# The shared expert's last 64 columns as one block, with two tiles on each half of the partitions

## The chip, the cores and the metric

One core of one Trainium2 chip. The time is the device time of one execution in microseconds; for the kernel before it is the median of three runs.

## What is computed

A transformer layer on 2 x 1024 tokens of width 256: modulated layer norm, a chunked linear attention with decay, a second modulated norm, then a mixture of 16 experts (4 for each token, inner width 176) plus a shared expert of inner width 704 that every token goes through. Only the shared expert is touched:

```python
def _silu_mul(gu, inter):
    return jax.nn.silu(gu[:, :inter]) * gu[:, inter:]
shared = _silu_mul(x @ shared_gate_up.T, SI) @ shared_down.T      # SI = 704, width 256
shared = shared * jax.nn.sigmoid(x @ shared_gate_vec.T)
...
return (shared + sparse).reshape(orig_shape)
```

## The kernel before

One program, each engine with an instruction stream of its own, ordered by semaphores that are written by hand. P is 128, and the 2048 tokens are NT = 16 tiles of 128.

The shared expert is done in four steps q = 0 to 3 of four tiles (512 tokens). Its 704 inner columns are padded with zeros to SM = 6 blocks of 128, so the sixth block has 64 real columns. For step q and block m:
- TensorE, `shared_hidden`: two half blocks, gate (g = 0) and up (g = 1), each 2 multiplies over the 256 input rows, 128 columns of `ws_gu` stationary, 512 tokens of `h2T` moving. The trace has two records for an fp32 multiply, so 4 for a half block. Gate goes to bank 0 or 2, up to bank 1 or 3, by the parity of m;
- ScalarE: `silu_shared` (gate to `s_silu`) and `copy_shared` (up to `s_up`), both double buffered;
- GpSimd: `shared_mult`, the product into `s_hid[:, m, :]`;
- TensorE, `shared_out` and `shared_down`: for each of the four tiles 6 multiplies over the blocks (12 records of 128x256), accumulated in one bank. Tiles 0 and 1 do their first five blocks before the wait for the sixth. In steps 0 and 1 tiles 2 and 3 use the same two banks again and wait for ScalarE, which scales the result into `acc`; in steps 2 and 3 (`late`) all four have banks, and VectorE takes the result.

Where this stands in the program:
- Attention runs as a software pipeline (`for s in range(NT + 8)`); its order of calls is fixed by hand on each engine. Step 0's twelve half blocks fill the pipeline's drain (`hidden_fill(k, i)`, i = 0 to 11).
- Then routing: TensorE counts tokens (`count_tokens`), VectorE computes slots and builds 128 one-hot tables (L1029, L1030), TensorE multiplies them (`place_tokens`, L1404). Between these, TensorE does `shared_out(0)` and the half blocks of step 1's blocks 0 to 3, then blocks 4 and 5 and `shared_out(1)`.
- Then 79 expert jobs of 128 rows (L1450 to L1475 on TensorE). For each, GpSimd issues a gather of rows (L708) and a scatter of results (L713). The first four gathers come after GpSimd's last `shared_mult` of step 1.
- Step 2's block 0 stands between the last jobs. Then the late steps: TensorE does blocks 1 to 5 of step 2, block 0 of step 3, `shared_out(2)`, blocks 1 to 5 of step 3, `shared_out(3)`. GpSimd alternates `shared_mult(q, m)` with loads of the experts' results (L737, table `loads`), of which most wait for a result of VectorE first. VectorE sums the four experts' rows of a late and an early tile at a time (L1083 to L1086), finishes the four early tiles, then takes the four late tiles out of the banks (L1106, L1092, L1094), in each late step.

Loads: `sp.dma_start` on SP's queue, in program order, `ws_gu` and `ws_d` at L360 and L361, the experts' weights at L362, and the stores of hidden rows at L365 behind them.

## Time and profile before

| | |
|---|---|
| median of 3 runs | 538.66 us (537.77 to 539.45) |
| profiled execution | 537.64 us, its span 535.8 us |
| TensorE busy | 503.4 us, 94% |
| GpSimd, VectorE, ScalarE busy | 328.9, 305.8, 208.5 us |
| gate and up records (L1344) | 192 of 128x512, 86.6 us |
| down records (L1411) | of which 72 into `o_bank`, 21.6 us |
| multiplies of the shared expert on GpSimd (L680) | 24, 30.6 us, 1279 ns each |

Busy time of TensorE counts each record to a modelled end, and records overlap: the 596 ns that the page gives for one of 128x512 are longer than the distance from one to the next, which the chain of waits and the timeline show. The profile names engines PE (TensorE), PEld (its weight loads), DVE (VectorE), ACT (ScalarE), POOL (GpSimd). The chain of waits is followed back from the last instruction. A time in brackets behind an instruction is its engine's idle time before it, with what ended it; "issue" stands for nothing that the profile shows.

### The profile page before, as it was taken

How to read it: one execution, taken by the hardware profiler on the slowest of the kernel's cores; microseconds unless marked ns; L12 is line 12 of the kernel's file. 1: busy time of each engine (PE TensorE's matmuls, PEld its weight loads, DVE VectorE, ACT ScalarE, POOL GpSimd, SP SyncE). 2: the span in 40 equal slices, each digit the busy share in tenths (PEclk: the TensorE clock that was granted, in tenths of full speed). 3: DMA queues.
4: the chain of work that ended last, by engine and by line, in shares of the span. 5: the costliest groups of instructions: out<-in, count | busy, mean ns of one | idle time of the engine just before them, and what ended most of it. 6: DMA issues, size and time to landing. Idle time of an engine off the chain costs nothing.

```text
span 535.8 us, 9744 instructions
## 1 busy us (share of the span) xinstructions
PE 503.4 (94%) x2794; PEld 333.4 (62%) x2794; DVE 305.8 (57%) x882; ACT 208.5 (39%) x544; POOL 328.9 (61%) x342
## 2 busy tenths in 40 slices
PE   4998999999997987989999999999999999999947
PEld 3455666666664545745777777777777677547426
DVE  1489999998999345995122222232222222059897
ACT  2364665555643331242333334334343333330210
POOL 2336988787886452024477777777777777553350
PEclk9999999999999997999999999999999999999968
DMA  9991000000000005600233333333333333166451
GB/s 272 377 396 36 11 12 21 12 11 21 11 12 22 10 20 111 117 0 10 70 98 99 109 100 102 106 99 109 99 101 106 103 104 99 51 186 213 150 177 59
DMA packets 29222, 51.19 MB, mean 96 GB/s; under 512 B 5931, under 2 KB 21179, under 8 KB 29051
## 3 DMA queue, kind: packets, MB, share of 16 engines
q0 software_dynamic: 9888, 29.11, 17.3%
q1 hardware_dynamic: 17355, 18.86, 11.5%
q10 hardware_dynamic: 1936, 2.65, 1.6%
q8 instruction: 26, 0.43, 0.3%
q14 instruction: 17, 0.14, 0.1%
HBM read 36.06 MB, written 14.55 MB: 94 GB/s over the span
## 4 chain that ended last, share of the span: by engine, by line
PE 71%; DVE 14%; issue 6%; POOL 5%; DMA 3%; ACT 1%; SPq 0%; DVEq 0%; POOLq 0%
PE score_bank L1457 16%; PE score_bank L1344 10%; PE o_bank L1475 6%; PE y_bank L1475 5%; PE x_bank L1175 5%; PE v_bank L1189 4%; DVE row_hot L1029 3%; PE score_bank L1450 3%; PE o_bank L1244 2%; PE score_bank L1218 2%; PE y_bank L1305 2%; PE o_bank L1411 2%; DVE blk_hot L1030 2%; PE y_bank L1411 2%; PE v_bank L1466 1%
## 5 line engine op out<-in xcount | busy, mean ns | idle before, releaser
L1057 DVE TENSOR_TENSOR hid<-sg,score_bank 128x176 f32<-128x176 f32 x79 | 26.7, 337 | 155.0 <-ACT sg L572 155.0
L1457 PE MATMUL score_bank<-w_gu,xeT 128*128 x316 | 106.8, 460 | 0.5 <-ACT xeT L568 0.5
L713 POOL DMA_INDIRECT y_rows<-ys,choice_of x79 | 78.1, 989 | 30.0 <-issue 20.7
L708 POOL DMA_INDIRECT xg<-h_rows,token_of x79 | 76.8, 973 | 28.4 <-issue 23.3
L1344 PE MATMUL score_bank<-h2T,ws_gu 128*128 128x512 f32 x192 | 86.6, 596 | 1.7 <-issue 1.7
L1457 PEld LDWEIGHTS score_bank<-w_gu,xeT 128*128 128x128 f32 x316 | 53.7, 190 | 17.5 <-issue 0.7
L648 POOL TENSOR_TENSOR rms<-ss_eps,half_neg 128x16 f32<-128x16 f32 x16 | 46.6, 2911 | 20.4 <-DVE ss_eps L878 20.2
L1344 PEld LDWEIGHTS score_bank<-h2T,ws_gu 128*128 128x128 f32 x192 | 35.3, 190 | 38.1 <-issue 37.7
L680 POOL TENSOR_TENSOR s_hid<-s_silu,s_up 128x512 f32<-128x512 f32 x24 | 30.6, 1279 | 43.3 <-ACT s_up L519 43.1
L572 ACT ACTIVATE sg<-score_bank 128x176 f32<-128x176 f32 x79 | 25.1, 318 | 58.0 <-PE score_bank L1457 58.0
L1475 PE MATMUL o_bank<-w_d,hidT 88*128 x160 | 41.2, 379 | 0.0
L1475 PE MATMUL y_bank<-w_d,hidT 88*128 x156 | 40.1, 379 | 0.0
L839 DVE TENSOR_TENSOR probs_all<-score_bank,decay_t 128x512 f32<-128x512 f32 x64 | 39.6, 680 | 0.0
L1175 PE MATMUL x_bank<-w_qk,hT 128*128 128x512 f32 x64 | 32.0, 624 | 0.6 <-ACT hT L425 0.6
L513 ACT ACTIVATE s_silu<-score_bank 128x512 f32<-128x512 f32 x24 | 14.3, 597 | 46.6 <-PE score_bank L1344 40.2
L630 POOL TENSOR_TENSOR rope_b<-qk,rope_t 128x256 f32<-128x256 f32 x16 | 17.8, 1110 | 21.7 <-ACT qk L434 21.6
L1450 PE MATMUL score_bank<-ident,xg 128*128 128x128 f32 x158 | 30.5, 275 | 0.4 <-DMA xg<-h_rows,token_of 0.2
L568 ACT COPY xeT<-score_bank 128x256 f32<-128x256 f32 x79 | 29.6, 376 | 1.4 <-PE score_bank L1450 0.5
L1189 PE MATMUL v_bank<-w_vg,hT 128*128 128x512 f32 x64 | 30.1, 593 | 0.0
L1411 PE MATMUL o_bank<-ws_d,s_hid 128*128 128x256 f32 x72 | 21.6, 452 | 7.9 <-issue 7.2
L1475 PEld LDWEIGHTS o_bank<-w_d,hidT 88*128 88x128 f32 x160 | 27.2, 190 | 2.3
L1450 PEld LDWEIGHTS score_bank<-ident,xg 128*128 128x128 f32 x158 | 21.5, 141 | 10.1 <-DMA xg<-h_rows,token_of 3.0
(179 smaller groups left out, 917.6 us busy)
## 6 DMA issues: line engine op xcount, KB each, us to landing
y<-y_rows POOLq DMA_DIRECT2D x16, 512.0 KB, 4.9
w_gu<-in_expert_gu SPq DMA_DIRECT2D x1, 5632.0 KB
w_d<-in_expert_d SPq DMA_DIRECT2D x1, 2816.0 KB
h_rows<-h SPq DMA_DIRECT2D x16, 128.0 KB, 1.7
out_rows<-result SPq DMA_DIRECT2D x16, 128.0 KB, 1.7
ws_gu<-in_shared_gu SPq DMA_DIRECT2D x1, 1536.0 KB, 11.0
x_all<-in_x SPq DMA_DIRECT2D x2, 640.0 KB, 9.3
xg<-h_rows,token_of POOLq DMA_INDIRECT x79, 2.8
```

The costliest lines, as they stand in the source:

```text
L648: pool.tensor_tensor(rms[k % B][:, :], ss_eps[k % B][:, :], half_neg[:, :], ALU.pow).then_inc(rms_done, 1)
L680: pool.tensor_tensor(s_hid[:, m, :], s_silu[m % 2][:, :], s_up[m % 2][:, :], ALU.mult).then_inc(s_hid_done, 1)
L708: pool.indirect_dma_start(xg[s % 4][:, :], None, h2_rows, bass.IndirectOffsetOnAxis(ap=token_of[:, s:s + 1], axis=0)).then_inc(gathered[s ...
L713: pool.indirect_dma_start(y_rows, bass.IndirectOffsetOnAxis(ap=choice_of[:, s:s + 1], axis=0), ys[s % 4][:, :], None).then_inc(y_stored[s ...
L839: dve.tensor_tensor(probs[k % B][:, g], score_bank[g][:, :, :], decay_t[:, g, :, :], ALU.mult).then_inc(probs_done, 1)
L1175: last = pe.matmul(x_bank[:, :], hT[k % B][:, c, :], w_qk[:, c, :], start=(c == 0), stop=(c == KC - 1))
L1189: last = pe.matmul(v_bank[:, :], hT[k % B][:, c, :], w_vg[:, c, :], start=(c == 0), stop=(c == KC - 1))
L1344: last = pe.matmul(bank[2 * (m % 2) + g], ws_gu[:, k, g, m * P:(m + 1) * P], h2T[:, k, q * 512:(q + 1) * 512], start=(k == 0), stop=(k == ...
L1411: last = pe.matmul(down_bank(q, t), s_hid[:, m, t * P:(t + 1) * P], ws_d[:, m, :], start=(m == 0), stop=(m == SM - 1))
L1450: last = pe.transpose(bank[u % 2][:, k * P:(k + 1) * P], xg[u][:, k * P:(k + 1) * P], ident[:, :])
L1457: last = pe.matmul(bank[2 + (u + 1) % 2][:, 0:2 * I_E], xeT[(u + 1) % 2][:, k, :], w_gu_flat[:, bass.ds(e * (KC * 2 * I_E) + k * 2 * I_E, ...
L1475: last = pe.matmul(bank[6 + (u + 1) % 2][:, 0:D], hidT[(u + 1) % 2][:, h, :], w_d_flat[:, bass.ds(e * (2 * D) + h * D, D)], start=(h == 0) ...
```

## The change

The last 64 gate and 64 up columns become one block of 128 columns. Its product has gate in partitions 0 to 63 and up in 64 to 127 of one bank. ScalarE moves them so that tiles 0 and 2 of the step lie in partitions 0 to 63 of `s_silu`, `s_up` and `s_hid`, tiles 1 and 3 in 64 to 127; GpSimd's multiply of this block is half as long. The last 64 rows of the down weights are loaded twice, into either half, and the last down product of a tile contracts 64 rows, of the half that its tile lies in. In `shared_out` these last products are now issued in pairs: tiles 0 and 1 after the wait, tiles 2 and 3 after both have done their five whole blocks. The loads of the shared weights are seven instead of two and leave the padding out.

```diff
+SF = SI // P
+ST = SI - SF * P
-        ws_gu = sb("ws_gu", [P, KC, 2, SM * P])
+        ws_gu = sb("ws_gu", [P, KC, 2, SF * P])
+        ws_gu_tail = sb("ws_gu_tail", [P, KC, 2, ST])
...
+            for k in range(KC):
+                sp.dma_start(ws_gu[:, k, :, :], shared_cols[:, k, :, 0:SF * P]).then_inc(ws_in, 16)
+                sp.dma_start(ws_gu_tail[:, k, :, :], shared_cols[:, k, :, SF * P:SI]).then_inc(ws_in, 16)
+            sp.dma_start(ws_d[:, 0:SF, :], shared_d[0:SF * P, :].rearrange("(m p) n -> p m n", p=P)).then_inc(ws_in, 16)
+            for i in range(2):
+                sp.dma_start(ws_d[ST * i:ST * (i + 1), SF, :], shared_d[SF * P:SI, :]).then_inc(ws_in, 16)
...
# silu_shared (copy_shared alike, from tail[ST:2 * ST] into s_up)
+                if m < SF:
+                    act.activation(s_silu[m % 2][:, :], bank[2 * (m % 2)], ACT.Silu).then_inc(s_silu_done, 1)
+                else:
+                    tail = bank[2 * (m % 2)].rearrange("p (i j t) -> p i j t", j=2, t=P)
+                    for j in range(2):
+                        last = act.activation(s_silu[m % 2][ST * j:ST * (j + 1), 0:2 * P].rearrange("p (i t) -> p i t", t=P), tail[0:ST, :, j, :], ACT.Silu)
+                    last.then_inc(s_silu_done, 1)
...
# shared_mult
+                n = 4 * P if m < SF else 2 * P
+                pool.tensor_tensor(s_hid[:, m, 0:n], s_silu[m % 2][:, 0:n], s_up[m % 2][:, 0:n], ALU.mult).then_inc(s_hid_done, 1)
...
# shared_hidden
+                if m == SF:
+                    at_least(pe, s_silu_done, i - 1)
+                    if 0 in halves:
+                        for k in range(KC):
+                            last = pe.matmul(bank[2 * (m % 2)], ws_gu_tail[:, k, :, :].rearrange("p s n -> p (s n)"), h2T[:, k, q * 512:(q + 1) * 512],
+                                             start=(k == 0), stop=(k == KC - 1))
+                        last.then_inc(s_gu_ready, 2)
+                    return
...
+                    if m == 1:
+                        at_least(pe, s_up_done, i - 1)
...
-                    pe.wait_ge(ws_in, 16 * 2)
+                    pe.wait_ge(ws_in, 16 * 7)
...
+            def shared_down(q, t):
+                for m in range(SF):
+                    pe.matmul(down_bank(q, t), s_hid[:, m, t * P:(t + 1) * P], ws_d[:, m, :], start=(m == 0), stop=False)
+
+            def shared_down_tail(q, t):
+                rows = slice(ST * (t % 2), ST * (t % 2 + 1))
+                pe.matmul(down_bank(q, t), s_hid[rows, SF, t // 2 * P:(t // 2 + 1) * P], ws_d[rows, SF, :],
+                          start=False, stop=True).then_inc(s_y_ready, 1)
...
                 for t in range(2):
-                    shared_down(q, t, [SM - 1])
+                    shared_down_tail(q, t)
                 for t in range(2, SHARED_T):
                     y_bank_free(q, t)
-                    shared_down(q, t, range(SM))
+                    shared_down(q, t)
+                for t in range(2, SHARED_T):
+                    shared_down_tail(q, t)
```

## Rows read from the trace of the kernel before

**Rows 1.** The page, part 2: the TensorE clock granted in 40 slices, in tenths.

```profile
PEclk9999999999999997999999999999999999999968
```

**Rows 2.** The chain of waits in order of time: start, length in us, what.

```profile
200.36 3.43 PE score_bank L1344 x8
...
242.71 6.94 PE score_bank L1344 x16
...
249.65 2.16 PE o_bank L1411 x10
...
511.73 7.19 issue
...
518.92 4.61 PE o_bank L1411 x10
```

**Rows 3.** Timeline, TensorE's last table product: start, length, engine, line, operation, [idle before].

```profile
242.39 0.33 PE L1404 MATMUL x_bank<-blk_hot,row_hot 128*128 128x79 bf16 x4 [0.72 <-DVE blk_hot L1030]
```

**Rows 4.** Timeline, GpSimd in the job loop.

```profile
400.00 0.97 POOL L708 DMA_INDIRECT xg<-h_rows,token_of  x1 [0.30 <-issue]
...
401.28 0.99 POOL L713 DMA_INDIRECT y_rows<-ys,choice_of  x1 [0.30 <-issue]
```

**Rows 5.** The chain again, 168 to 180 us: products on part of the array.

```profile
169.44 1.07 PE score_bank L1218 x16
...
176.89 0.64 PE o_bank L1241 x4
```

**Rows 6.** Timeline, 202 to 207 us.

```profile
202.15 0.73 POOL L673 TENSOR_TENSOR h<-h_scaled,mod_rows 128x256 f32<-128x256 f32 x1
...
202.83 1.27 POOL L680 TENSOR_TENSOR s_hid<-s_silu,s_up 128x512 f32<-128x512 f32 x1
...
204.19 0.17 DVE L917 COPY logits<-y_bank 128x17 f32<-128x17 f32 x1 [3.20 <-PE y_bank L1336]
...
204.56 1.27 POOL L680 TENSOR_TENSOR s_hid<-s_silu,s_up 128x512 f32<-128x512 f32 x1 [0.46 <-ACT s_up L519]
...
204.90 0.95 DVE L935 CAST choice<-top_i 128x4 f32<-128x4 uint32 x1
...
206.39 0.17 DVE L917 COPY logits<-y_bank 128x17 f32<-128x17 f32 x1
```

**Rows 7.** Timeline, 246 to 262 us, before the first job.

```profile
246.99 1.27 POOL L680 TENSOR_TENSOR s_hid<-s_silu,s_up 128x512 f32<-128x512 f32 x1 [3.44 <-ACT s_up L519]
...
254.44 0.47 ACT L591 ACTIVATE acc<-o_bank,shared_gate 128x256 f32<-128x256 f32 x1 [4.16 <-PE o_bank L1411]
...
254.97 2.86 PE L1411 MATMUL o_bank<-ws_d,s_hid 128*128 128x256 f32 x12
...
261.33 1.45 PE L1457 MATMUL score_bank<-w_gu,xeT 128*128 x4 [0.48 <-ACT xeT L568]
```

**Rows 8.** Timeline, VectorE and GpSimd, 485 to 500 us.

```profile
485.94 2.56 DVE L1085 SCALAR_TENSOR_TENSOR xg<-y,weight,xg 128x256 f32<-128x256 f32 x1
...
486.92 1.28 POOL L680 TENSOR_TENSOR s_hid<-s_silu,s_up 128x512 f32<-128x512 f32 x1
...
498.82 0.47 DVE L1106 SCALAR_TENSOR_TENSOR total<-y_bank,shared_gate,xg 128x256 f32<-128x256 f32 x1
...
499.33 0.99 DVE L1092 TENSOR_TENSOR total_g<-total,mod_rows 128x256 f32<-128x256 f32 x1
```

**Rows 9.** Timeline, the end.

```profile
529.67 0.48 DVE L1106 SCALAR_TENSOR_TENSOR total<-x_bank,shared_gate,xg 128x256 f32<-128x256 f32 x1
...
532.26 0.48 DVE L1106 SCALAR_TENSOR_TENSOR total<-v_bank,shared_gate,xg 128x256 f32<-128x256 f32 x1 [1.19 <-PE v_bank L1411]
...
533.24 0.42 DVE L1094 TENSOR_TENSOR result<-total_g,x_all 128x256 f32<-128x256 f32 x1
```

**Rows 10.** Stretches of 1 us: busy time of each engine, then PEclk, DMA.

```profile
514.00:515.00 1.00, 0.00 (x0) 0.00 (x0) 0.72 (x3) 0.00 (x0) 0.22 (x1) 0.58 0.00 0
...
524.00:525.00 1.00, 1.00 (x5) 0.83 (x5) 1.00 (x4) 0.00 (x0) 0.00 (x0) 0.80 0.29 99
```

More of the change, by code:

```diff
@@ L359, in _ @@
             sp.dma_start(w_r[:, :, :], router_w.rearrange("(k p) e -> p k e", p=P)).then_inc(w_r_in, 16)
-            sp.dma_start(ws_gu[:, :, :, :], shared_gu.rearrange("(k p) s n -> p k s n", p=P)).then_inc(ws_in, 16)
-            sp.dma_start(ws_d[:, :, :], shared_d.rearrange("(m p) n -> p m n", p=P)).then_inc(ws_in, 16)
+            shared_cols = shared_gu.rearrange("(k p) s n -> p k s n", p=P)
+            for k in range(KC):
[4 more added lines that the diff above has]
+                sp.dma_start(ws_d[ST * i:ST * (i + 1), SF, :], shared_d[SF * P:SI, :]).then_inc(ws_in, 16)
             sp.dma_start(w_gu[:, :, :, :], expert_gu.rearrange("e (k p) n -> p e k n", p=P)).then_inc(w_e_in, 16)
@@ L512, in silu_shared @@
                     act.wait_ge(rot_done, NT)
-                act.activation(s_silu[m % 2][:, :], bank[2 * (m % 2)], ACT.Silu).then_inc(s_silu_done, 1)
+                if m < SF:
[5 more added lines that the diff above has]
+                    last.then_inc(s_silu_done, 1)
             def copy_shared(q, m):
@@ L518, in copy_shared @@
                 at_least(act, s_hid_done, i - 1)
-                act.copy(s_up[m % 2][:, :], bank[2 * (m % 2) + 1]).then_inc(s_up_done, 1)
+                if m < SF:
+                    act.copy(s_up[m % 2][:, :], bank[2 * (m % 2) + 1]).then_inc(s_up_done, 1)
+                else:
+                    tail = bank[2 * (m % 2)].rearrange("p (i j t) -> p i j t", j=2, t=P)
+                    for j in range(2):
+                        last = act.copy(s_up[m % 2][ST * j:ST * (j + 1), 0:2 * P].rearrange("p (i t) -> p i t", t=P), tail[ST:2 * ST, :, j, :])
+                    last.then_inc(s_up_done, 1)
             def silu_fill(k, m):
@@ L679, in shared_mult @@
                 pool.wait_ge(s_up_done, q * SM + m + 1)
-                pool.tensor_tensor(s_hid[:, m, :], s_silu[m % 2][:, :], s_up[m % 2][:, :], ALU.mult).then_inc(s_hid_done, 1)
+                n = 4 * P if m < SF else 2 * P
+                pool.tensor_tensor(s_hid[:, m, 0:n], s_silu[m % 2][:, 0:n], s_up[m % 2][:, 0:n], ALU.mult).then_inc(s_hid_done, 1)
             def mult_fill(k, m):
@@ L1407, in place_tokens @@
                     last.then_inc(tokens_ready, 1)
-            def shared_down(q, t, parts):
-                for m in parts:
-                    last = pe.matmul(down_bank(q, t), s_hid[:, m, t * P:(t + 1) * P], ws_d[:, m, :],
-                                     start=(m == 0), stop=(m == SM - 1))
-                if parts[-1] == SM - 1:
-                    last.then_inc(s_y_ready, 1)
+            def shared_down(q, t):
[5 more added lines that the diff above has]
+                          start=False, stop=True).then_inc(s_y_ready, 1)
             def shared_out(q):
@@ L1421, in shared_out @@
                     y_bank_free(q, t)
-                    shared_down(q, t, range(SM - 1))
+                    shared_down(q, t)
                 pe.wait_ge(s_hid_done, (q + 1) * SM)
                 for t in range(2):
-                    shared_down(q, t, [SM - 1])
+                    shared_down_tail(q, t)
                 for t in range(2, SHARED_T):
                     y_bank_free(q, t)
-                    shared_down(q, t, range(SM))
+                    shared_down(q, t)
+                for t in range(2, SHARED_T):
+                    shared_down_tail(q, t)
             def y_bank_free(q, t):
```

## The prediction

> **What bounds the kernel now.** I read the page's clock row first, then the chain of waits in order of time, then the timeline around each piece of the shared expert, to see which engine is late there.
>
> TensorE is granted full speed in nearly all of the span; the low slices lie in the routing (200 to 220 us) and at the end [rows 1]. The time is not one TensorE bound. The chain changes hands, and the shared expert sits in five places on it [rows 2]:
> - the drain of the attention pipeline (173 to 204 us) ends on eight records of the sixth block of step 0 (halves 10 and 11). A record of 128x512 takes 3.43 / 8 = 0.43 us, a half block (4 records) 1.72 us;
> - from 215 to 242 us VectorE builds the one-hot tables and TensorE's fills wait for it (0.72 us before the last table product) [rows 3];
> - from 242.7 to 260.4 us TensorE runs blocks 4 and 5 of step 1 (16 records, 6.94 us) and step 1's down products, and the job loop starts behind it;
> - the job loop is GpSimd's: gather and scatter follow each other with 0.30 us of issue and no wait, 2.57 us a job [rows 4]. It keeps its length and moves with its start;
> - from 474 us VectorE's sums set the pace, and GpSimd, which waits for their results before it loads the next rows, holds TensorE: 7.19 us idle before step 3's down products at 518.92 [rows 2].
>
> **What the change takes away.** Each step of the shared expert loses one half block: 4 x 1.72 = 6.9 us of TensorE. Each step's last down product contracts 64 rows instead of 128, in pairs on different halves of the array. Where the trace has a product on part of the rows (16 records on 32 rows, 256 columns each) it takes 1.07 us [rows 5], against 16 x 0.216 = 3.5 us one after the other (0.216 is 2.16 / 10, from the down product of 249.65 [rows 2]), so the parts do run at once; a pair may save up to 0.43 us. The gate-and-up multiply of the last block on GpSimd falls from 1.27 us to the 0.73 us of a 128x256 row [rows 6]. ScalarE gets four instructions for two; at no more than the 0.47 us of a 128x256 row [rows 7] that is 1.9 us for 1.2.
>
> **Place 1, the drain.** Half 11 goes, so the logits of tile 14 come 1.72 us earlier, at 202.47 instead of 204.19. But tile 15's input leaves GpSimd only at 202.15 + 0.73 = 202.88 [rows 6], so its transpose starts at about 203.1, its copy waits for ScalarE's four small instructions (until about 203.5), and its logits come at about 204.9 instead of 206.39: 1.5 us. VectorE has its own hurdle. The cast of tile 14's choice took 0.95 us because the multiply of 204.56 was running; it ends with it [rows 6]. After the change the cast comes at 203.2, under the multiply of 202.83, which ends at 204.10, and the short multiply follows at once until 204.85. Operations with two SBUF inputs also wait for GpSimd: at 498.82 the one that reads a PSUM bank took 0.47 us, the next one, all from SBUF, 0.99 us under the same multiply [rows 8]. The one-hot of tile 14 has two SBUF inputs, so I let it wait: logits 15 at 205.3, gain 1.1. Bounds 1.0 and 1.7; I take 1.2. The Trainium skill, "SBUF — State Buffer", "Who interferes with whom", has this as a lock that is held for a whole instruction by whoever comes first; by that page alone the one-hot waits and the gain is 1.1, without the lock it would be 1.5.
>
> **Place 2, the tables.** VectorE's chain keeps its length (the four multiplies over it are whole blocks). TensorE waits for it three times near the end, 0.41, 1.16 and 0.72 us (the last [rows 3]): 2.3 us to spare. Nothing gained, nothing lost.
>
> **Place 3, before the jobs.** Block 4 runs as before; its multiply ends at 246.99 + 1.27 = 248.26 [rows 7]. Half 11 of step 1 was the cover for it: the down products started at 249.65 [rows 2]. Without it TensorE is free at 247.9 and waits for the multiply until 248.3. So of 1.72 us only 1.3 arrive. The first pair saves nothing: the third tile needs the bank that ScalarE empties from 254.44 on, after the first tail, and starts at 254.97, whatever the second tail does [rows 7]. The second pair saves nothing either: both tiles are now ready together, so ScalarE's two copies of up to 0.47 us stand one behind the other before the first job's copy. At a change of the array's shape I charge 0.2 us, from four full records of 128 columns (0.108 each, half of 0.216) between two groups on part of the columns, which took 0.64 instead of 0.43 [rows 5]: none to two on the path. Gain 0.9 to 1.4, I take 1.15. The gathers start after the short last multiply, at about 250.2, and have landed long before 259, so they don't take over. The Trainium skill, "TensorEngine Tiling (Array Packing)", "Key Properties", says that changing the tiling mode drains the engine, which speaks against this change; with that charge on every pair the four tails of a step save nothing (0.43 against two switches of 0.2).
>
> **Place 4, VectorE's sums.** At 485.94 a sum took 2.56 us, since GpSimd issued loads and then ran the multiply of step 2's last block (486.92, 1.28 us) [rows 8]. The multiply shrinks by 0.55 and VectorE resumes by that much earlier. TensorE's saved 1.7 us of step 2, and of step 3, go into its idle 7.19 us, which becomes about 10: nothing. Bounds 0.3 and 0.7; I take 0.55.
>
> **Place 5, the end, a loss.** Step 3's down products still start when GpSimd has done block 4, which hangs on VectorE. The last multiply has 7 us of cover, so neither ScalarE's four instructions nor its own shortening counts. But the order is new. Before: tile 2 whole, then tile 3 whole, so VectorE handles tile 2 from 529.67 while TensorE works until 532.24, and only tile 3's three operations (532.26 to 533.24 + 0.42 = 533.66, 1.40 us) stand behind [rows 9]. After: both tails at the very end. With as many records one after the other as now, tile 3's tail ends at 532.24 and tile 2's 0.43 earlier, at 531.81; VectorE then needs 1.40 for each, a little less for the first since they overlap: about 534.55, a loss of 0.9. With both pairs run at once (0.86 less) and no switch it is 0.5, with three switches of 0.2 it is 1.1. I take 0.9.
>
> **Left out at nothing.** The loads: seven issues for two on SP's queue, each about 0.45 us, delay only the expert weights' load behind them (needed at 260 us) and the stores of hidden rows (after 50 us). Bytes fall by 0.13 MB, 512 packets of 256 bytes are new. Block 1's added wait is for copies long done. The first fill at 173.5 waits for the loads 130 us after they land. ScalarE is idle most of the time in every stage.
>
> **Sum.** 1.2 + 1.15 + 0.55 - 0.9 = 2.0 us. The profiled execution took 537.64 us, 1.84 outside its span of 535.8; it would become 535.6. The median of the three runs, 538.66, lies 1.0 higher, and the same difference gives 536.7. What a measurement here can tell from no change is about 0.3%, 1.6 us.
>
> **Rivals.**
> A, the early stages pay in full (0.22): the one-hot is not held, no switch costs anything, pairs overlap: 1.6 + 1.5 + 0.65 - 0.5 = 3.3, so 535.4. For it: the 1.07 us of the row groups. Against: the GpSimd input at 202.88 and the 0.99 us row.
> B, the gains are nibbled (0.30): 1.0 + 0.9 + 0.3 - 1.15 = 1.05, so 537.6. One switch more in the first job, or the clock coming back later in the tables' stage than TensorE's 2.3 us allow, is enough. Here too belongs that the halves of the array don't run at once; that costs under 0.4 us, as it is hardly on the path.
> C, slower (0.05), the clock at the end: it is at 0.58 in the microsecond from 514, 2.6 us after TensorE stopped, and at 0.80 from 524, 5.3 us after it resumed [rows 10]. The first ten records of the end took 4.61 us instead of 2.16 for it. TensorE's idle stretch now grows to 10 us. If its clock came back later, each microsecond of delay would cost half a microsecond. To turn my gain of 2.0 into a loss of 1.6 it must come back 7.2 us later, so only at the end: 540.3. The same wake-up time after 204 us speaks against it.
> D (0.03): the loads' small packets hold the attention's inputs before 40 us, where the DMA engines are full: 0.5 to 1.5 us given back, no change.
>
> **Chances and range.** My forecast 0.40, with gains of 1.6 to 2.7 (536.0 to 537.0). Faster by over 0.3%: 0.40 + 0.22 = 0.62. Within: 0.30 + 0.03 = 0.33. Slower: 0.05. The range takes in A with half a microsecond below for an early clock return and a full overlap, and B with D on top: 534.4 to 538.4.
>
> **What would show it.** Logits of the last tile 1.1 to 1.5 us earlier; the cast again stretched. TensorE idle 0.4 us before step 1's down products. First job's product 2.2 to 2.6 us earlier than 261.33 [rows 7]. Job loop of the same length. The idle stretch before the end near 10 us. Two VectorE tiles after TensorE's last product instead of one. I would be wrong if the job loop's start doesn't move, if its length does, or if TensorE's clock falls in a new place.

## The result and the profile after

| | before | after |
|---|---|---|
| median (range, runs) | 538.52 us (536.37 to 539.45, 11) | 535.29 us (534.5 to 537.89, 11) |
| profiled execution, its span | 537.64, 535.8 us | 535.01, 533.2 us |

The kernel after is faster: ratio 0.9954, 95% interval 0.9934 to 0.9973, which is 2.5 us with 1.5 to 3.6 around it. The medians lie 3.2 us apart, inside that interval. The profiled executions differ by 2.63 us. The forecast was 2.0 us, 536.7 with a range of 534.4 to 538.4.

First the page of the kernel after: busy time by engine, and the granted clock in 40 slices. 

```profile
PE 494.5 (93%) x2778; PEld 325.8 (61%) x2778; DVE 305.1 (57%) x882; ACT 209.2 (39%) x552; POOL 326.5 (61%) x342
...
PEclk9999999999999997999999999999999999999968
```

The clock row is that of [rows 1], digit for digit. TensorE's busy time fell by 9 us and the span by 2.6. Where the rest stayed is read from the chain of waits of the kernel after (start, length, what), in order of time:

```profile
200.24 1.72 PE score_bank L1366 x4
...
507.14 8.75 issue
515.90 4.44 PE o_bank L1442 x10
```

The drain now ends on four records instead of eight. The idle stretch before step 3's down products is 8.75 us instead of 7.19 [rows 2]: there 1.6 us of the two saved late half blocks (3.4 us) went. Another 1.2 went into step 2's down products, ahead of which TensorE now waits 0.55 and 0.98 us for GpSimd's multiplies and waited 0.34 before.

To place the difference I cut both spans at the same events and took the length of each stretch from the timelines. In the right columns stand the second profiles of both kernels, taken by experiments below.

| stretch, us | before | after | before again | after again |
|---|---|---|---|---|
| start to step 0's first half block | 173.50 | 173.39 | 174.34 | 173.62 |
| to the next attention product | 1.79 | 1.79 | 3.48 | 3.23 |
| place 1, to the count of tokens | 32.58 | 31.25 | 32.58 | 31.25 |
| place 2, to the last table product | 34.52 | 34.54 | 33.70 | 34.50 |
| place 3, to the first job's product | 18.94 | 18.18 | 18.94 | 18.18 |
| jobs, to GpSimd's first load of results | 207.07 | 206.93 | 206.88 | 207.29 |
| place 4, to its last such load | 46.38 | 45.68 | 46.50 | 45.84 |
| place 5, to TensorE's last end | 17.44 | 16.52 | 17.38 | 16.07 |
| and to VectorE's last result | 1.44 | 2.75 | 1.45 | 2.75 |
| to the end | 2.14 | 2.17 | 2.15 | 2.17 |
| span | 535.8 | 533.2 | 537.4 | 534.9 |

Places 1, 3 and 4 bring 1.33, 0.76 and 0.70 us in one pair of profiles, 1.33, 0.76 and 0.66 in the other; place 5 costs 0.39 and nothing. The first, second, fourth and sixth line differ between executions of one kernel, by up to 1.7 us, which is taken up at the end.

**Place 1.** Timeline of the kernel after, 202 to 205 us:

```profile
202.36 0.17 DVE L938 COPY logits<-y_bank 128x17 f32<-128x17 f32 x1 [1.48 <-PE y_bank L1357]
...
203.06 0.94 DVE L956 CAST choice<-top_i 128x4 f32<-128x4 uint32 x1
...
204.03 0.70 DVE L964 TENSOR_TENSOR onehot<-iota_f,choice 128x64 bf16<-128x64 f32 x1
...
204.28 0.60 PE L1357 MATMUL y_bank<-w_r,h2T 128*128 128x32 f32 x4 [0.97 <-ACT h2T L512]
...
204.95 0.17 DVE L938 COPY logits<-y_bank 128x17 f32<-128x17 f32 x1
```

Tile 14's logits come at 202.36, before at 204.19, those of tile 15 at 204.95 instead of 206.39 [rows 6]. The cast is stretched as before, and the one-hot behind it takes 0.70 us under the short multiply. But the router's product ends at 204.88, when the one-hot is done too: both paths arrive together. Tile 15's logits are 1.44 us earlier; 0.11 of that is the earlier start, and 1.33 is place 1.

**Place 3.** First a line from the timeline of the kernel before. It gives the true start of the down products; the 249.65 of [rows 2] is where the chain ends the record ahead of them, whose modelled length of 0.59 us is longer than its 0.43 on the path.

```profile
249.49 2.32 PE L1411 MATMUL o_bank<-ws_d,s_hid 128*128 128x256 f32 x10
```

Timeline of the kernel after, 246 to 260 us:

```profile
246.89 2.43 PE L1442 MATMUL o_bank<-ws_d,s_hid 128*128 128x256 f32 x10 [0.36 <-POOL s_hid L701]
...
249.15 2.32 PE L1442 MATMUL y_bank<-ws_d,s_hid 128*128 128x256 f32 x10
...
251.40 0.48 PE L1446 MATMUL o_bank<-ws_d,s_hid 64*128 64x256 f32 x1
...
251.41 0.48 PE L1446 MATMUL y_bank<-ws_d,s_hid 64*128 64x256 f32 x1
...
251.72 0.38 PE L1446 MATMUL o_bank<-ws_d,s_hid 64*128 64x256 f32 x1
...
252.14 0.47 ACT L611 ACTIVATE acc<-o_bank,shared_gate 128x256 f32<-128x256 f32 x1 [4.04 <-PE y_bank L1446]
...
252.66 2.43 PE L1442 MATMUL o_bank<-ws_d,s_hid 128*128 128x256 f32 x10 [0.56 <-ACT acc L611]
...
257.81 0.66 PE L1485 MATMUL score_bank<-ident,xg 128*128 128x128 f32 x4
...
257.91 0.47 ACT L611 ACTIVATE acc<-o_bank,shared_gate 128x256 f32<-128x256 f32 x1 [4.94 <-PE y_bank L1446]
...
258.64 0.65 ACT L588 COPY xeT<-score_bank 128x256 f32<-128x256 f32 x2
...
259.15 1.15 PE L1492 MATMUL score_bank<-w_gu,xeT 128*128 x3 [0.68 <-ACT xeT L588]
```

TensorE waited 0.36 us for block 4's multiply. The tails of a pair do run at once: their first records start at 251.40 and 251.41, the second ones 0.32 later. From the last full record's end (249.15 + 10 x 0.2165 = 251.31) to the pair's end (251.72 + 0.21) are 0.62 us, where four full records take 0.87. The second pair, with the change back to the whole array behind it, takes 0.73: the fourth tile's ten full records start at 254.92 and end at 257.08, and the job's first product starts at 257.81. The third tile then waits 0.56 us for ScalarE, and at 257.91 ScalarE's copies of both tiles stand ahead of the job's copy.

**Place 4.** Timeline of the kernel after, 483 to 490 us:

```profile
483.67 0.95 DVE L1106 SCALAR_TENSOR_TENSOR xg<-y,weight,xg 128x256 f32<-128x256 f32 x1
...
484.60 0.99 POOL L701 TENSOR_TENSOR s_hid<-s_silu,s_up 128x256 f32<-128x256 f32 x1
489.04 0.35 DVE L1104 TENSOR_SCALAR xg<-y,weight 128x256 f32<-128x256 f32 x1 [1.06 <-DMA y<-y_rows]
...
493.97 3.69 DVE L1115 TENSOR_TENSOR result<-total_g,x_all 128x256 f32<-128x256 f32 x1
```

And of the kernel before, the write of the same result and two later ones:

```profile
496.42 2.48 DVE L1094 TENSOR_TENSOR result<-total_g,x_all 128x256 f32<-128x256 f32 x1
...
502.02 0.43 DVE L1094 TENSOR_TENSOR result<-total_g,x_all 128x256 f32<-128x256 f32 x1 [0.39 <-DMA out_rows<-result]
...
504.19 0.42 DVE L1094 TENSOR_TENSOR result<-total_g,x_all 128x256 f32<-128x256 f32 x1 [0.89 <-DMA out_rows<-result]
```

The sum that took 2.56 us before [rows 8] takes 0.95, another one 0.94; the multiply is itself stretched to 0.99. VectorE gains 1.1 us, and spends 1.06 of it in a wait for rows at 489.04. Later the write of a result takes 3.69 us instead of 2.48, and the product behind it 0.42 instead of the 0.99 of [rows 8], which is 0.64 lost. What is gained is 1.28 us of waits for stores of results, at 502.02 and 504.19.

**Place 5.** Timeline of the kernel after, the end:

```profile
520.18 2.32 PE L1442 MATMUL y_bank<-ws_d,s_hid 128*128 128x256 f32 x10
...
527.58 0.48 PE L1446 MATMUL x_bank<-ws_d,s_hid 64*128 64x256 f32 x1
...
527.58 0.48 PE L1446 MATMUL v_bank<-ws_d,s_hid 64*128 64x256 f32 x1
...
528.31 0.48 DVE L1127 SCALAR_TENSOR_TENSOR total<-x_bank,shared_gate,xg 128x256 f32<-128x256 f32 x1 [2.27 <-PE v_bank L1446]
...
530.60 0.43 DVE L1115 TENSOR_TENSOR result<-total_g,x_all 128x256 f32<-128x256 f32 x1
```

Two VectorE tiles now stand behind TensorE's last product, one before [rows 9], as predicted.

### The profile page after: what moved, and what is told of

Its sections match the earlier page's. It is cut to its first block, busy times and chain, and to the rows that moved or that the text cites. A ratio compares the mean times of both kernels' runs of the same rounds, so it can differ in the third digit from the quotient of the medians.

```text
span 533.2 us, 9731 instructions
## 1 busy us (share of the span) xinstructions
PE 494.5 (93%) x2778; PEld 325.8 (61%) x2778; DVE 305.1 (57%) x882; ACT 209.2 (39%) x552; POOL 326.5 (61%) x342
## 4 chain that ended last, share of the span: by engine, by line
PE 72%; DVE 14%; issue 5%; POOL 4%; DMA 3%; ACT 1%; SPq 0%; DVEq 0%; POOLq 0%
PE score_bank L1492 17%; PE score_bank L1375 8%; PE y_bank L1510 6%; PE o_bank L1510 6%; PE x_bank L1196 5%; PE v_bank L1210 4%; PE score_bank L1485 3%; DVE row_hot L1050 3%; PE o_bank L1265 2%; PE score_bank L1239 2%; PE y_bank L1326 2%; DVE blk_hot L1051 2%; PE o_bank L1442 2%; PE x_bank L1501 2%; PE v_bank L1501 1%
## 5 line engine op out<-in xcount | busy, mean ns | idle before, releaser
L1375 PE MATMUL score_bank<-h2T,ws_gu 128*128 128x512 f32 x160 | 73.1, 598 | 1.7 <-issue 1.7
L701 POOL TENSOR_TENSOR s_hid<-s_silu,s_up 128x512 f32<-128x512 f32 (+1 forms) x24 | 28.5, 1195 | 42.2 <-ACT s_up L534 40.1
L1375 PEld LDWEIGHTS score_bank<-h2T,ws_gu 128*128 128x128 f32 x160 | 29.1, 190 | 31.4 <-issue 31.2
L1442 PE MATMUL o_bank<-ws_d,s_hid 128*128 128x256 f32 x60 | 18.6, 470 | 10.8 <-issue 8.8
L1510 PEld LDWEIGHTS y_bank<-w_d,hidT 88*128 88x128 f32 x156 | 26.5, 190 | 2.1
```

Source lines behind the costliest of these rows:

```text
L1375: last = pe.matmul(bank[2 * (m % 2) + g], ws_gu[:, k, g, m * P:(m + 1) * P], h2T[:, k, q * 512:(q + 1) * 512], start=(k == 0), stop=(k == ...
L1442: pe.matmul(down_bank(q, t), s_hid[:, m, t * P:(t + 1) * P], ws_d[:, m, :], start=(m == 0), stop=False)
L1510: last = pe.matmul(bank[6 + (u + 1) % 2][:, 0:D], hidT[(u + 1) % 2][:, h, :], w_d_flat[:, bass.ds(e * (2 * D) + h * D, D)], start=(h == 0) ...
```

## The experiments

Each kernel is the one after with one edit, unless it says otherwise. Ratios, with their 95% interval, are to the kernel before measured beside each; a median is not to be compared with one of another experiment, as each group had its own measurement of before (538.47 us for 1 to 4, 538.73 for 5 to 8, 538.67 for 9 to 12).

**1. The half block put back.** The unread up half of the last block is computed again, so that TensorE works as long as before; all the rest is the change.

```diff
                         last.then_inc(s_gu_ready, 2)
+                    if 1 in halves:
+                        at_least(pe, s_up_done, i - 1)
+                        for k in range(KC):
+                            pe.matmul(bank[2 * (m % 2) + 1], ws_gu_tail[:, k, :, :].rearrange("p s n -> p (s n)"), h2T[:, k, q * 512:(q + 1) * 512],
+                                      start=(k == 0), stop=(k == KC - 1))
                     return
```

> The changed kernel with the half block put back as idle work: after the last block's four records, TensorE runs four more of the same size into the bank that the up half used, and nobody reads them. All else stays changed. Theory (only the drain and the stage before the jobs pay for TensorE's work): the last tile's logits come 1.3 us later again and the first job's product another 0.8 to 1.3 us later, the late steps don't move, so 2.1 to 2.6 us over the changed kernel. Rival (every half block is on the path): 4 x 1.72 = 6.9 us over it. Rival (none is): 0.

Measured: 539.54 us against 538.47, ratio 1.0026 (1.0007 to 1.0045); span 537.4. Place 1 is 32.58 again, exactly as before; place 3 is 19.27, 0.33 longer than before; place 4 is 46.85. So without the saved half block the rest of the change gives nothing at places 1 and 3, and costs 0.33 us at place 3, from the tails in pairs and ScalarE's part together; the kernel as a whole is then a little slower than before. Over the kernel after it is 3.9 us by the ratios and 4.2 by the spans, where 2.1 to 2.6 were expected: 1.33 and 1.09 are places 1 and 3, and 1.17 is place 4, which was not to move.

**2. The multiply at full length.**

```diff
-                n = 4 * P if m < SF else 2 * P
+                n = 4 * P
```

> The changed kernel with GpSimd's multiply of the last block at the full 512 columns; the upper half of its output is not used. Theory (VectorE's operations with two SBUF inputs and its casts stand still under such a multiply): in the drain the one-hot of tile 14 ends 0.5 us later and pushes the last logits by 0.3 to 0.5 us, in the late steps VectorE's sums lose 0.3 to 0.6 us at step 2's last block, and nothing changes at the end; together 0.6 to 1.1 us over the changed kernel. Rival (the multiply's length is hidden): within 0.2 us, with the same distances between VectorE's operations.

Measured: 537.11 us, ratio 0.997 (0.9953 to 0.9987); span 535.4. Place 1 is 31.93, 0.68 more than after: timeline of this kernel,

```profile
202.43 0.22 DVE L964 TENSOR_TENSOR onehot<-iota_f,choice 128x64 bf16<-128x64 f32 x1
...
204.94 2.48 POOL L701 TENSOR_TENSOR s_hid<-s_silu,s_up 128x512 f32<-128x512 f32 x2
...
205.30 0.93 DVE L956 CAST choice<-top_i 128x4 f32<-128x4 uint32 x1
...
206.26 1.24 DVE L964 TENSOR_TENSOR onehot<-iota_f,choice 128x64 bf16<-128x64 f32 x1
...
207.71 0.16 DVE L938 COPY logits<-y_bank 128x17 f32<-128x17 f32 x1
```

At 205.30 and 206.26 the cast and the one-hot each last to the end of one of the two multiplies, and the logits wait for them. So the short multiply gives half of place 1, once the half block is saved. The Trainium skill, "SBUF — State Buffer", "Who interferes with whom", has an exclusive lock, for which an instruction of VectorE with two inputs in SBUF contends with one of GpSimd that reads SBUF, and which the prediction weighed; the trace agrees, with 1.24 us for the one-hot that took 0.22 at 202.43, with no multiply beside it. Place 4 is 45.52, no longer than with the short multiply, though its sum takes 2.56 us again:

```profile
486.26 2.56 DVE L1106 SCALAR_TENSOR_TENSOR xg<-y,weight,xg 128x256 f32<-128x256 f32 x1
```

So the multiply's length is not what shortened place 4, and that half of the expectation missed.

**3. Each late tail right after its tile.** For tiles 2 and 3 of the late steps the old order.

```diff
                 for t in range(2, SHARED_T):
                     y_bank_free(q, t)
                     shared_down(q, t)
+                    if q >= EARLY:
+                        shared_down_tail(q, t)
                 for t in range(2, SHARED_T):
-                    shared_down_tail(q, t)
+                    if q < EARLY:
+                        shared_down_tail(q, t)
```

> The changed kernel, but in steps 2 and 3 tile 2 gets its last product before tile 3's down products begin, as before the change; in steps 0 and 1 the pairs stay. Theory (the order of the last products costs VectorE's whole handling of tile 2 at the end): TensorE ends 0.6 to 0.9 us later, since the second pair no longer runs at once, but only one tile's three operations (1.40 us) stand behind it instead of two (2.69 us): 0.4 to 0.7 us under the changed kernel at the end, nothing elsewhere. Rival (the order is free): the end gets 0.6 to 0.9 us longer.

Measured: 536.35 us, ratio 0.9966 (0.9951 to 0.998); span 532.5. Timeline of this kernel:

```profile
519.99 2.32 PE L1442 MATMUL y_bank<-ws_d,s_hid 128*128 128x256 f32 x10
...
528.21 0.70 PE L1446 MATMUL v_bank<-ws_d,s_hid 64*128 64x256 f32 x2
```

From TensorE's last end to the last result there are 1.43 us again instead of 2.75. TensorE in turn needs 8.92 us from the second tile on (519.99 to 528.91) where the kernel after needs 8.10 (520.18 to 528.28), both at full clock: 0.82 more, since the tails of tiles 2 and 3 no longer share the array. That leaves 0.5 for the old order, and the expectation held. From the last load to the last result it is 18.83 us, 0.44 less than in the first profile of the kernel after. The second profile of that kernel has 18.82 all the same, since TensorE's clock came back about 0.9 us sooner in it than in the first, and its first ten records took 3.98 us instead of 4.44. The ratios, whose intervals overlap, don't tell the two orders apart.

**4. Step 3's down products by block, not by tile.** The 40 full records start behind the multiplies of blocks 0 to 2, then 3, then 4, over all four tiles.

```diff
-            def shared_down(q, t):
-                for m in range(SF):
+            def shared_down(q, t, blocks=range(SF)):
+                for m in blocks:
...
+                if q == SHARED_STEPS - 1:
+                    for blocks in (range(0, 3), range(3, 4), range(4, 5)):
+                        pe.wait_ge(s_hid_done, q * SM + blocks[-1] + 1)
+                        for t in range(SHARED_T):
+                            if blocks[0] == 0:
+                                y_bank_free(q, t)
+                            shared_down(q, t, blocks)
+                    pe.wait_ge(s_hid_done, (q + 1) * SM)
+                    for t in range(SHARED_T):
+                        shared_down_tail(q, t)
+                    return
```

> The changed kernel, but step 3's down products are spread over the time in which TensorE waits for GpSimd: blocks 0 to 2 of all four tiles as soon as block 2 is multiplied, then block 3, then block 4, then the four last products. Theory (TensorE idles 8.75 us there because the multiplies of blocks 3 and 4 stand behind loads that wait for VectorE, and loses its clock by it): TensorE is done within 4 us of block 4's multiply, at full clock, and VectorE becomes the bound: four tiles at 1.31 us after its last early tile, about 2.2 us under the changed kernel. Rival (TensorE's extra reads or the bank order delay something): less than 1 us.

Measured: 532.79 us, ratio 0.991 (0.9881 to 0.9939); span 531.0, the shortest of all. Timeline of this kernel, the end:

```profile
519.20 0.38 PE L1446 MATMUL v_bank<-ws_d,s_hid 64*128 64x256 f32 x1
...
523.48 0.48 DVE L1127 SCALAR_TENSOR_TENSOR total<-o_bank,shared_gate,xg 128x256 f32<-128x256 f32 x1
...
528.39 0.42 DVE L1115 TENSOR_TENSOR result<-total_g,x_all 128x256 f32<-128x256 f32 x1
```

TensorE is done at 519.6, and VectorE takes the four tiles in one run from 523.48. The end is then VectorE's alone.

**5. The kernel after again**, for a second profile.

> The changed kernel once more, beside the others, to see which of its stages move from execution to execution. Theory: the stages between the first fill and the first job, and the job loop, keep their length within 0.1 us, if TensorE keeps its clock when it starts the fills at 173 us (in one other kernel it did not, and the four records took 3.60 us instead of 1.96); the late steps vary by up to 1.3 us with waits for the stores of results, and the end by up to 1 us with the moment at which the clock comes back. Rival: the stages I read as the change's gain move by a microsecond by themselves.

Measured: 536.88 us against 538.73, ratio 0.9958 (0.9938 to 0.9979); its profile stands in the table above.

**6. The half block put back in the late steps only** (experiment 1 with `if q >= EARLY:`).

> The changed kernel with the idle half block put back in steps 2 and 3 only. Theory (TensorE waits for GpSimd there, so its half blocks are free): nothing before the late steps moves, TensorE's idle time before step 3's down products gets 3.4 us shorter at most, and the kernel stays within 0.5 us of the changed one; the waits for stores of results that the padded kernel showed in this stage come and go by themselves. Rival (the late half blocks are on the path after all): 1.2 us or more over the changed kernel.

Measured: 536.77 us, ratio 0.9966 (0.9944 to 0.9988); span 532.9. Place 4 is 45.81, place 5 19.24 in all, the idle stretch 7.2 us instead of 8.75. The late half blocks cost nothing.

**7. TensorE kept busy before the last wait.** Sixteen unread records ahead of step 3's down products.

```diff
+                if q == SHARED_STEPS - 1:
+                    pe.wait_ge(s_up_done, q * SM + 4)
+                    for i in range(4):
+                        for k in range(KC):
+                            pe.matmul(bank[3], ws_gu[:, k, 1, 0:P], h2T[:, k, q * 512:(q + 1) * 512],
+                                      start=(k == 0), stop=(k == KC - 1))
                 pe.wait_ge(s_hid_done, (q + 1) * SM - 1)
```

> The changed kernel with 16 idle records of 128x512 (6.9 us of TensorE) in its wait before step 3's down products, into a bank that is free; nobody reads them. Theory (the end is slow because the clock fell in the wait of 8.75 us): granted clock 1.00 throughout, the first ten down records take 2.2 us instead of 4.44, TensorE ends 2.2 us earlier; VectorE's last early tile is then the next bound, and the kernel gains 1.5 to 2.3 us. Rival (the clock is not what holds the end): 0, or slower by what the records delay.

Measured: 536.82 us (532.9 to 537.57), ratio 0.9939 (0.9906 to 0.9972); span 535.1. The records ran from 509.20 to 516.2, TensorE was idle for 1.9 us, and the clock fell all the same. Stretches of 1 us of this kernel (busy time of each engine, then PEclk, DMA):

```profile
516.00:517.00 1.00, 0.23 (x1) 0.00 (x0) 1.00 (x1) 0.07 (x1) 1.00 (x2) 1.00 0.60 213
...
518.00:519.00 1.00, 0.89 (x3) 0.71 (x4) 1.00 (x4) 0.46 (x2) 0.44 (x2) 0.68 0.88 307
```

The expectation missed in this profile; experiment 10 closes the gap. Two of the seven executions took 532.9 and 533.05 us, with a mean clock of 0.994 and 0.997 for the 0.984 of the profiled one. No profile shows where theirs held.

**8. Down products by block in every step**: experiment 4, and in steps 0 to 2 blocks 0 to 3 of tiles 0 and 1 before the wait for block 4.

> The changed kernel with step 3's down products spread over the wait, as in the split kernel before, and in the other steps the first two tiles' down products of blocks 0 to 3 before the wait for block 4's multiply. Theory (before the jobs TensorE waits 0.36 us for that multiply and starts cold behind it): the first job's product comes 0.4 to 0.6 us earlier than in the split kernel, which stood at 2.2 us under the changed one; together 2.6 to 2.8 us under it. Rival: ScalarE's copies before the first job hold it, and nothing is added.

Measured: 534.36 us (531.55 to 534.6), ratio 0.9898 (0.9863 to 0.9934); span 532.4. Place 3 is 17.54, 0.64 less than after: with eight records each of tiles 0 and 1 to do first, block 4's multiply is no longer waited for.

**9. The kernel before again**, for a second profile.

> The kernel before once more, for a second profile. What is asked: whether 46.38 us between GpSimd's first and last load of the experts' results (late steps) is a property of the kernel or of one execution. If the shorter multiply brings the 0.70 us (the prediction's step, place 4), this profile shows 46.2 to 46.5 again and VectorE's sum stretched to about 2.5 us. If it is waits for result stores and for rows to land that differ from one execution to the next, it shows 45.5 to 46.2, with waits on stores below the 1.28 us (0.39 + 0.89) of the first profile. The stretches before 242 us are to repeat: 32.6, 34.5, 18.9. Time 538.5.

Measured: 538.09 us against 538.67, ratio 0.9994 (0.9977 to 1.0011). Place 4 is 46.50, with waits for stores of 0.64 and 0.76 us. Timeline of this profile:

```profile
503.79 0.42 DVE L1094 TENSOR_TENSOR result<-total_g,x_all 128x256 f32<-128x256 f32 x1 [0.64 <-DMA out_rows<-result]
...
505.83 0.43 DVE L1094 TENSOR_TENSOR result<-total_g,x_all 128x256 f32<-128x256 f32 x1 [0.76 <-DMA out_rows<-result]
```

These are the signs that the expectation gave for the shorter multiply. Experiment 2, which has the long multiply and a short place 4, rules that out, and a third possibility is left that the expectation had not named: these waits are a property of the kernel before, but not of its multiply.

**10. Twenty unread records instead of sixteen** (`range(5)` in experiment 7).

> The kernel after with 20 unread records of 128x512 ahead of step 3's down products (16 in the experiment before, which left TensorE idle for 1.9 us, and its clock fell all the same). 20 records run from 509.2 to about 517.9, so that no idle is left before the wait ends at 518. Theory (the fall of the clock follows the idle time, however short): clock 1.00 throughout, first ten down records 2.2 instead of 4.1 to 4.4, TensorE's last end 1.8 to 2.2 us earlier; the time gains 0.5 to 1.5, since VectorE's twelve operations on the late tiles then follow at their own pace. Rival (the 512-column records count too little, or the clock falls on its own schedule): 0.50 again for some microseconds, first ten records over 4. The records themselves may push the wait's end out by up to 0.5 us if they end late.

Measured: 534.91 us (534.62 to 535.03) against 538.67, ratio 0.9928 (0.9911 to 0.9944); span 533.2. Timeline of TensorE in this kernel:

```profile
509.01 8.75 PE L1456 MATMUL score_bank<-h2T,ws_gu 128*128 128x512 f32 x20
517.94 2.43 PE L1442 MATMUL o_bank<-ws_d,s_hid 128*128 128x256 f32 x10 [0.18 <-POOL s_hid L701]
```

Only 0.18 us of idleness is left. A stretch of 1 us of the same kernel (columns as above):

```profile
518.00:519.00 1.00, 1.00 (x5) 0.90 (x6) 1.00 (x3) 0.29 (x1) 0.57 (x1) 1.00 0.80 270
```

The clock stays at full speed, here and in the next ten microseconds. The first ten down records take 2.43 us instead of 4.44, and from the last load to the last result it takes 17.21 us, where the two profiles of the kernel after have 19.27 and 18.82 and experiment 7 has 18.89. So 1.6 to 2.05 us is what the fall of the clock costs the kernel after at the end.

**11. The kernel before with only its down products by block** (experiment 4's split, with block 5 as a fourth part).

> The kernel before, without the change, with step 3's down products split by block over all four tiles (blocks 0 to 2, then 3, then 4, then 5, each behind GpSimd's multiply of that block). In the kernel after the same split brought 3.6 us on the medians (536.4 to 532.8). If that gain is independent of the change, it brings 3 to 4 us here, 535.0: as much as the whole change. If it needs the change (TensorE's saved half blocks, which left it idle 1.6 us longer ahead of these products), it brings 1.6 less, 536.8. TensorE's last end then lies 5 to 8 us ahead of VectorE's last result.

Measured: 536.56 us, ratio 0.9972 (0.9953 to 0.9991); span 533.5. From the last load to the last result it takes 17.06 us, for 18.88 without the split; in the kernel after the split brings 19.27 down to 16.91. With the second profile of the kernel after, 18.82, it is 1.9 there. Both end on VectorE's sums, so the split stands beside the change and does not need it. The median by itself, 536.56, is what the expectation had for a split that needs the change (536.8); its 3.6 us came from two medians measured apart, and the profiles give 1.8 here and 1.9 to 2.4 there.

**12. The kernel before with its loads split into eight**, the padding still loaded.

```diff
-            sp.dma_start(ws_gu[:, :, :, :], shared_gu.rearrange("(k p) s n -> p k s n", p=P)).then_inc(ws_in, 16)
+            for k in range(KC):
+                sp.dma_start(ws_gu[:, k, :, 0:640], shared_cols[:, k, :, 0:640]).then_inc(ws_in, 16)
+                sp.dma_start(ws_gu[:, k, :, 640:704], shared_cols[:, k, :, 640:704]).then_inc(ws_in, 16)
...
```

> The kernel before with the shared experts' weights loaded by eight descriptors instead of two (the padding still loaded). If the loads cost nothing, the first fill begins at 173.0 to 173.9 as in all profiles so far and the stages behind it keep their lengths. Rival D of the prediction (small packets hold the attention's inputs) would begin it at 174.0 to 175.0.

Measured: one execution, 539.41 us, span 537.6. The first half block begins at 174.28. That is outside what I wrote for free loads and inside what I wrote for rival D, but the kernel before begins at 173.50 and 174.34 in its two profiles, so no cost is visible; one execution can't exclude a small one.

## Why the prediction was right, and where not

**Place 1** (forecast 1.2, bounds 1.0 to 1.7): 1.33. The one-hot was held, but for 0.5 us and not longer, and TensorE's path ended at the same moment, at 204.88, as the prediction's own 204.9 had it. So the hold under the short multiply cost nothing, where the prediction's 205.3 had it cost 0.4. Experiment 1 gives all 1.33 back, experiment 2 half of it: both the half block and the shorter multiply are needed.

**Place 2** (nothing): 34.54 for 34.52.

**Place 3** (forecast 1.15, bounds 0.9 to 1.4): 0.76, below the bound; the term was mis-sized. The first job's product came 2.18 us earlier, of which places 1 and 3 are 2.09, forecast 2.2 to 2.6. TensorE waited for the multiply (0.36 us, forecast 0.4), and yet not 1.3 but 1.18 us arrived at the down products: they started 5.92 us after the last table product (240.97 to 246.89), before 7.10 (242.39 to 249.49). The forecast had measured from the 249.65 of [rows 2], which is 0.16 late. From there to the third tile's start it took 5.77 us (246.89 to 252.66) where it took 5.48 (249.49 to 254.97 [rows 7]), 0.29 lost. Three things make it up: the first record behind a wait takes 0.32 us instead of 0.216; the first tail starts 0.09 late, at the change of the array's shape (4.51 us for twenty records, which need 4.32, less that first 0.10); and ScalarE starts 0.74 after the first tail's start (251.40 to 252.14), where it started 0.63 after it (253.81 to 254.44 [rows 7]). From the third tile to the job it is 6.49 for 6.36: the second pair saves 0.14, and ScalarE's two copies, which stand one behind the other as predicted, cost 0.26 (257.81 to 259.15 is 1.34, before 1.08). 1.18 - 0.29 - 0.13 = 0.76. The charge of 0.2 for a change of shape was too high (0.09 each way), but the first record behind the wait and ScalarE's later start stood at nothing, and the start before was misread by 0.16. Against experiment 1 place 3 gains 1.09 (19.27 to 18.18), which is what the saved half block gives beside the tails; they take back 0.33.

**Place 4** (forecast 0.55, bounds 0.3 to 0.7): 0.70 and 0.66. The size is right and the step is wrong. It said "The multiply shrinks by 0.55 and VectorE resumes by that much earlier". VectorE did resume earlier, by 1.1 us, but it then waited 1.06 us for rows; and with the full multiply (experiment 2) place 4 is as short. What is left are waits for stores of results, 1.28 and 1.40 us in the two profiles of before, none in those of after; half of that, 0.64, is lost again around the longer write of a result. In experiment 2, where VectorE's operations are as long as before, they are nearly the whole difference: 0.48 us for 1.28, where place 4 is 0.86 shorter. They answer to how long a store takes to land. The view of the tile `result` of the kernel before, 494 to 510 us, has for its stores:

```profile
DMA to landing us min/median/max: 1.7/2.0/3.3
```

and that of the kernel after:

```profile
DMA to landing us min/median/max: 1.7/1.7/1.9
```

The longest store took 3.3 us before and 1.9 after. All five profiles of kernels with a full last half block in the early steps (before twice, experiments 1, 11, 12) have a store of 3.2 to 3.5 us and waits of 1.05 to 1.5; seven of the nine others have none above 2.0 and no wait, experiments 2 and 3 have one of 3.1 and waits of 0.5 and 0.2. Experiments 1 and 6 run GpSimd and VectorE on the same schedule to 0.1 us up to this point, and only the first has the slow store. What slows it stays open. No run was made that isolates it.

**The late half blocks free**: held. Idle 8.75 for 7.19 (I had said about 10, which leaves out that step 2's down products wait for GpSimd too), and experiment 6 puts the work back at no cost.

**Place 5** (forecast a loss of 0.9, bounds 0.5 to 1.1): 0.39 in one pair of profiles (19.27 for 18.88), nothing in the other (18.82 for 18.83), both below the bound. VectorE's part held: 1.31 us more of its work stand behind TensorE. What was mis-sized is TensorE's own time. From the first down product to its last end it took 13.30 and 13.23 us before (518.92 to 532.22, 520.57 to 533.80), and 12.38 and 11.91 after (515.90 to 528.28, 518.06 to 529.97). The pairs that run at once are only 0.27 of this: at full clock the stretch takes 10.36 with the change (517.94 to 528.30 in experiment 10) and, by my estimate, 10.63 without (48 records at 0.216, 0.10 for the first, 0.16 for the modelled end of the last). The rest is the clock. Its low stretch costs 2.67 and 2.60 us before, 2.02 and 1.55 after, 0.65 and 1.05 less, since it came back 4.1 and 3.2 us after TensorE resumed instead of 5.3 and 5.4. 1.31 - 0.27 - 0.65 = 0.39, and with 1.05 it is nothing. At an equal clock the loss would be 1.04, near the forecast; the forecast had an early return of the clock in its range, and at nothing in the 0.9. Why it came back sooner is open: experiment 6 has an idle stretch of 7.20 us, as long as before, and its ten records take 4.41, as after. Stretches of 1 us of the kernel after, to be laid beside [rows 10]:

```profile
519.00:520.00 1.00, 1.00 (x4) 0.80 (x3) 0.97 (x4) 0.00 (x0) 0.00 (x0) 0.50 0.00 0
520.00:521.00 1.00, 1.00 (x6) 0.90 (x5) 1.00 (x4) 0.00 (x0) 0.00 (x0) 0.98 0.38 131
```

**The sum.** 1.33 + 0.76 + 0.70 - 0.39 = 2.40, and 0.20 from stretches that I had at nothing (0.11 at the start, 0.14 in the jobs, less 0.05). Forecast: 2.0. Place 3's shortfall of 0.4 and place 5's excess of 0.5 nearly cancel. Of the rivals, A had place 5's full overlap right and place 3 wrong; C did not happen (the clock came back sooner, not later); D left no trace. So the sum came out near the forecast in part by luck: of its four terms one stood in its bounds for its own reason, one for another reason, and two outside. In the second pair of profiles the places give 2.76 (1.33 + 0.76 + 0.66 + 0.01), and the rest takes 0.26 back; the lines that I had at nothing move by more than that from one execution to the next.

## What to carry to other kernels

Work taken from an engine pays only where that engine is waited for last: 6.9 us of TensorE went in four pieces, and only the two in front of a busy successor paid (1.33 and 0.76 of 1.72 each). Price each piece against its next obstacle, and test a reason by putting back its part alone: place 4's number was right for a reason that one edit refuted. A term that rests on the clock is worth a second profile of each kernel. Before the last consumer, order products by the operand that comes late and not by tile; that split, of a few lines, gave 1.8 us without the change and 1.9 to 2.4 with it, and with the change it makes the two kernels with the lowest ratios (experiments 4 and 8, 0.991 and 0.9898, four executions each; their intervals overlap, and only just touch that of the kernel after).

## What the runs showed that I had not expected

**The clock falls after a short idle stretch, in some executions.** Before step 0's first half block TensorE is idle for 1.65 us in every profile. In the kernel after the clock held in the first profile and not in the second. Timeline of TensorE, first profile:

```profile
173.39 1.96 PE L1375 MATMUL score_bank<-h2T,ws_gu 128*128 128x512 f32 x4 [1.65 <-issue]
```

The same in the second profile, where the four records take 3.39 us:

```profile
173.62 3.39 PE L1375 MATMUL score_bank<-h2T,ws_gu 128*128 128x512 f32 x4 [1.65 <-issue]
```

A stretch of 1 us of the second profile:

```profile
174.00:175.00 1.00, 1.00 (x2) 0.42 (x2) 0.39 (x2) 0.00 (x0) 0.11 (x1) 0.50 0.00 0
```

The granted clock goes to its lower level, 1.2 GHz, and the four records with what follows take 1.44 us longer. Seven of the fourteen profiles have this (3.2 to 3.5 us up to the next attention product instead of 1.8), of both kernels. It is more than half of what the change brings. What decides between the two is open. Experiment 7 shows the same at the end after 1.9 us of idleness, and experiment 10 that with four more unread records in its place the clock stays.

**Place 2 has two lengths too.** It is 33.70 and 33.69 in experiments 9 and 12 and 34.4 to 34.6 in the other twelve; in before again the clock falls 5 us later there than in before (at 211.9 instead of 207.0). Whether the one brings the other was not tried. The first line of the table lies between 172.99 and 174.34 over the fourteen profiles, the sixth between 206.88 and 207.29, for reasons that were not looked for. A stage table of two profiles for each kernel was needed to tell the change's parts from this.
